# Ten products on an identity tile ahead of the first linear product, left out

**Profile.** One profiled execution on the slowest core, in us unless ns is written; L12 is line 12 of the kernel. 1 busy time (PEld: TensorE's weight loads), 2 busy tenths in 40 slices (PEclk: granted clock), 3 DMA queues, 4 the chain that ended last, 5 costly groups with the idle time before them and its releaser, 6 DMA issues.

```text
span 115.9 us, 2887 instructions
## 1 busy us (share of the span) xinstructions
PE 111.7 (96%) x1160; PEld 94.5 (82%) x1160; DVE 84.5 (73%) x200; ACT 41.8 (36%) x78; POOL 22.0 (19%) x58
## 2 busy tenths in 40 slices
PE   4999999999999999999999999999999999999991
PEld 4978788888888877788788888787888889999991
DVE  0266537898988889999989988040298989788862
ACT  5063802730860526994026990006301011010100
POOL 4025000210488885300003300003100000000000
PEclk9999999999999999999999999999999999999999
DMA  1799998000000000000005199946699999999625
GB/s 66 206 347 270 408 433 353 20 8 0 0 0 0 3 0 0 3 6 0 0 11 226 7 269 266 266 112 226 127 297 291 325 369 395 402 395 363 230 98 181
DMA packets 10846, 20.23 MB, mean 175 GB/s; under 512 B 2192, under 2 KB 3248, under 8 KB 10416
## 3 DMA queue, kind: packets, MB, share of 16 engines
q1 hardware_dynamic: 10688, 19.98, 52.4%
q10 hardware_dynamic: 144, 0.07, 0.2%
HBM read 15.76 MB, written 5.59 MB: 184 GB/s over the span
## 4 chain that ended last, share of the span: by engine, by line
PE 96%; POOL 1%; issue 0%; DVE 0%; POOLq 0%
PE cv L830 12%; PE bank L780 10%; PE bank L782 9%; PE bank L783 9%; PE cv L832 5%; PE cv L875 4%; PE bank L766 4%; PE bank L794 3%; PE ps_h L738 3%; PE cv L722 3%; PE ps_h L744 3%; PE bank L796 3%; PE bank L795 3%; PE bank L773 3%; PE ps_h L741 3%; PE bank L770 3%
## 5 line engine op out<-in xcount | busy, mean ns | idle before, releaser
L780 PE MATMUL bank<-x_hi,w_hi 128*128 128x512 f32 x48 | 19.1, 398 | 0.0
L783 PE MATMUL bank<-x_lo,w_hi 128*128 128x512 f32 x48 | 18.7, 390 | 0.0
L782 PE MATMUL bank<-x_hi,w_lo 128*128 128x512 f32 x48 | 18.7, 389 | 0.0
L386 ACT ACTIVATE x<-bank 128x512 f32<-128x512 f32 x16 | 9.6, 598 | 18.4 <-PE bank L796 17.1
L605 DVE TENSOR_TENSOR cv<-cv,both 128x256 f32<-128x256 f32 x15 | 6.5, 432 | 10.2 <-PE cv L840 10.2
L488 DVE TENSOR_TENSOR x_lo<-x,x_hi 128x512 fp32r<-128x512 f32 x16 | 11.5, 753 | 3.2 <-ACT x_hi L339 3.2
L324 POOL TENSOR_TENSOR x<-x 128x512 f32<-128x512 f32 x4 | 6.9, 1715 | 32.2 <-ACT x L386 32.2
L610 DVE COPY_PREDICATED x<-mask,cv 128x512 f32<-128x512 int32 (+1 forms) x16 | 11.4, 722 | 0.5
L783 PEld LDWEIGHTS bank<-x_lo,w_hi 128*128 128x128 f32 x48 | 9.0, 188 | 2.0
L780 PEld LDWEIGHTS bank<-x_hi,w_hi 128*128 128x128 f32 x48 | 9.0, 188 | 1.8
L782 PEld LDWEIGHTS bank<-x_hi,w_lo 128*128 128x128 f32 x48 | 9.0, 188 | 1.7
(11 more groups left out here) (205 smaller groups left out, 231.2 us busy)
## 6 DMA issues: line engine op xcount, KB each, us to landing
g<-shifts SPq DMA_DIRECT2D x16, 256.0 KB, 6.0
y<-x SPq DMA_DIRECT2D x15, 256.0 KB, 7.3
x<-xt SPq DMA_DIRECT2D x3, 1024.0 KB, 9.3
x_hi<-shifts SPq DMA_DIRECT2D x8, 256.0 KB, 8.1
x_lo<-shifts SPq DMA_DIRECT2D x8, 256.0 KB, 8.1
shifts<-kpad SPq DMA_DIRECT2D x2, 640.0 KB, 3.9
x<-xt SPq DMA_DIRECT2D x4, 256.0 KB, 5.0
w_f<-wt SPq DMA_DIRECT2D x3, 256.0 KB, 5.1
```

The source lines that it names most:

```text
L780: T.matmul(bank[o][:], w_hi[:, k, P * o:P * (o + 1)], x_hi[:, t % 2, k], start=(k == 0), stop=False)
L782: T.matmul(bank[o][:], w_lo[:, k, P * o:P * (o + 1)], x_hi[:, t % 2, k], start=False, stop=False)
L783: last = T.matmul(bank[o][:], w_hi[:, k, P * o:P * (o + 1)], x_lo[:, t % 2, k], start=False, stop=False)
```

**Starting point.**

| what | value |
|---|---|
| time, median of 3 runs | 118.24 us (117.46 to 118.31) |
| the profiled execution's own time | 117.7 us |
| its span | 115.9 us |
| TensorE products (PE) busy | 111.7 us, 96% of the span |
| VectorE busy | 84.5 us, 73% |
| ScalarE busy | 41.8 us, 36% |
| GpSimd busy | 22.0 us, 19% |
| chain of waits that ended last | PE 96%, POOL 1% |
| the ten products on the identity (line 875) | 4.63 us from 1.65 us on, 20 records |
| granted TensorE clock, mean over the core | 1.000 |

**Computes.**

```python
# layer 0: a linear layer plus low-rank experts, two of eight for each token
base = einsum('btd,od->bto', x, W)
logits = einsum('btd,ed->bte', x, Wr) + bias           # 5.0 at the language's expert
gates = softmax over the two largest logits, 0 elsewhere
h = einsum('btd,erd->bter', x, A)
x = x + base + 2.0 * einsum('bter,bte,eor->bto', h, gates, B)
# layer 1: a causal convolution of length 512 for each of the 32 channels
K = 2 * einsum('hn,hnl->hl', Ct, exp(dtA[:, :, None] * arange(512))).real
y = causal_conv(x, K) + x * D[:, None]
x = x + y * (arange(512) < length[:, None])
```

**Modification.** The loop of ten products is taken out, and its constant with it. Each was a 128x128 float32 product of the identity with itself into the first 128 columns of the PSUM tile `cv1`; nothing reads the result, and the next writer of that place starts an accumulation of its own. The wait for the identity tile stays.

```diff
-WARM = 10
...
             pe.wait_ge(s_ident, 1)
-            for _ in range(WARM):
-                T.matmul(cv1[:, 0:P], ident[:], ident[:], start=True, stop=True)
             first_linear(0)
             first_linear(1)
```

**Estimate beforehand.** The prediction took TensorE to bound the kernel. It added 2.1 us for the clock's rise and took back 0.1 us for an earlier start, 2.0 us in sum from 118.2 us: 120.2 us, range 119.2 to 121.2 us.

**Effect.** Run time went up by 1.4%.

Without the ten products the kernel takes 119.28 us (median of 4 runs, 118.65 to 120.24) against 118.11 us before (median of 4 runs). The ratio is 1.0143 with a 95% interval of 1.0095 to 1.019: slower by 1.1 to 2.2 us. The profiled execution took 119.27 us with a span of 117.5 us, 1.6 us more than the span before. One profile further down, that of the kernel with five products, was taken of the longest execution of its kernel (121.46 us, median 119.89 us), and only its first 16 us are read.

What follows compares the result with a forecast made beforehand.

Steps and rivals of the forecast that it cites:

- the ten products stood on no needed path: Before the first linear product: the 4.63 us of removed products delayed nothing, as its high weights were ready only at 6.20 us.
- The 0.1 us that it gave back for an earlier start: At the first linear product: without the ten products it can start at most about 0.1 us earlier, taken off the time.
- the ten products change TensorE's pace: At the kernel's start: they ran at the slow pace, which doubled close to 7.3 us, read as 1.2 to 2.4 GHz.
- the rise term: In the first linear products: half pace until the clock rises, 2.3 us added at 5.6 us, 1.5 at 4, taken as 2.1.
- no later idle time of TensorE would absorb the loss: After the linear products: TensorE is busy 29.94 and 30.00 of 30 us, so the 2.0 us reaches the end.
- strongest other end: At the first linear products: their operands or first instructions cause the slow start; time stays 118.2 us; within 1% had chance 0.13.

**Why the prediction was right, and what in it was off.**

The prediction said 120.2 us, 2.0 us above the kernel before, with a range of 119.2 to 121.2 us. The kernel took 119.28 us against 118.11 us, a ratio of 1.0143 (1.0095 to 1.019), so it is slower by 1.1 to 2.2 us. The way and the cause came out as said, but the addition was 1.17 us and not 2.0 us, and the time lies only 0.1 us above the low end of the range; that it fell inside is partly luck. The main cause is that TensorE now meets the linear products at half pace, 1.2 GHz, and the clock rises only while they run: in the profiled execution nine of them took about 0.425 us each before the pace rose to 0.23 us, where with the ten identity products only two did. The stretch of 24 linear products at the start took 7.41 us in place of 6.16 us, and the trace's record of full clock begins at 10.31 us in place of 7.42 us.

- It held that the ten products stood on no needed path, as the first linear product waits for its weights. That held: without them it started at 6.58 us and, in a second profile, at 6.30 us, against 6.34 and 6.37 us with them. The 0.1 us that it gave back for an earlier start can't be told from the scatter of the DMA landing of W.
- It held that the ten products change TensorE's pace because they are work ahead of the linear products, with a clock that rises from 1.2 to 2.4 GHz. The runs bear that out. Ten products cut to 32 columns, which were done by about 2.9 us, left the kernel 1.72% slower than with the full ones (1.07 to 2.36%), as slow as with none. With fourteen full products the first two linear products took 0.55 us in place of 0.99 us. The pace agrees with the lower level: 512 columns in 0.425 us. The Trainium skill, "TensorE: Matmul & The Clock Gate", section "What's actually happening", says that the throttled clock is the default and that activity releases it; the products at 0.425 us after idling and at 0.23 us after work agree with that.
- The step that was off is the size of the rise term. It read 5.6 us from the start of work to the rise in one profile, allowed for 4 us, and took 2.1 us of added time for it. In the profiled execution the rise came 3.7 us after the first linear product, and the term measured 7.41 - 6.16 = 1.25 us; in a second profile of the same program it came after 5.7 us, near the 5.6 us read before, and the term was 8.31 - 6.16 = 2.15 us. The working itself held: half of the slow stretch, less the 0.5 us that the kernel before lost there too, gives 1.35 us for a rise after 3.7 us and 2.35 us for one after 5.7 us. What was taken as known was the moment of the rise, and the term is no constant of the program: it moved by 0.9 us between two executions. With the ten products the rise stood near 7.3 us in both profiles. The spread of the times can't be put down to the rise alone: four executions of the changed kernel lie from 118.65 to 120.24 us, but ten with fourteen products, where the rise fell ahead of the linear products in the one profile, lie from 116.99 to 118.92 us. The Trainium skill, "TensorE: Matmul & The Clock Gate", section "What's actually happening", says also that the clock's monitor does not restart with the kernel; two distances in two executions of one program agree with that, though no run here shows the monitor itself.
- It held that no later idle time of TensorE would absorb the loss. In the profile the delay of 1.49 us at the first router product, behind the 24 linear ones, was still 1.30 us at VectorE's last operation, with TensorE busy for 29.97 and 30.00 of 30 us in between.
- Its strongest other end, that the pace belongs to the first linear products themselves and the time stays at 118.2 us, is refuted by the fourteen products, with which none of the linear products ran at half pace, and by the changed kernel itself, in which nine or more did.

What stays open is what fixes the moment of the rise, and whether it is the size of the early products or TensorE's time at work that counts. A start 2 us earlier, with three products at 4.50 us and a gap of 0.37 us, brought it no nearer (11.0 us against 10.3 and 12.0 us with none). The tests with other early products had one profile each, so neither the effect of that gap nor a least amount of work can be taken from them.

**What to carry to other kernels.**

Work that fills an engine's unavoidable wait cost nothing here, and on TensorE it paid: look at what the first useful products cost from one start to the next, and compare it with the same products later, before taking out work whose result nobody reads. How many such products there are counts: ten or fourteen full ones that reach up to the first useful one gave the short time, while ten narrow ones, or five full ones followed by a gap of 2.76 us, were worth no more than none, and three full ones shortly ahead of the work left the kernel 1.2% slower (0.6 to 1.8%). Where a term hangs on a moment that moves between executions, one profile gives one sample of it, and the range has to be made from more.

**What the runs showed of the hardware.**

The profile's granted clock read 1.00 over the first 16 us of every trace, while products of one shape took 0.425 us and then 0.23 us from start to start. Such a full clock can stand for no record: in five of the eight traces the clock's records begin with full clock between 7.30 and 11.80 us, within about 0.1 us of the change of pace, and the other three hold no record of the clock at all. The starts of the products show the pace in every trace. The Trainium skill, "TensorE: Matmul & The Clock Gate", section "Seeing it yourself", warns that recorded clock events have been unreliable, and the three traces without any agree with that. From the first linear product to the rise it took 3.7 and 5.7 us in two executions of one and the same program.
